# Four GNN layers on one core: a new VectorE order in the last pass, more gathers ahead in layer 0, later scatters in layer 2

### Which function is being tuned?

```python
edge_index = jnp.stack([src, dst])
x = _layernorm(x + L0(x, edge_index, edge_attr_128))   # edge MLP, segment_sum to src, node MLP, batch norm
x = _layernorm(x + L1(x, src, dst))                    # mean of neighbours, one linear
x = _layernorm(x + L2(x, edge_index, edge_type_8))     # 8 relation matrices, sum / degree by dst, relu
x = _layernorm(x + L3(x, edge_index))

# L3, the layer of the last pass
mask = sigmoid(relu(xc @ W1[:d] + xn @ W1[d:] + b1) @ W2 + b2)[:, 0]
w = mask / (segment_sum(mask, row)[row] + 1e-09)
agg = segment_sum(w[:, None] * xn, row)
out_emb = where((deg > 0)[:, None], 0.5 * x + 0.5 * agg, x)
return relu(out_emb @ Wl + bl)
```

### Which lines change?

In layer 0's edge pass 19 groups are gathered ahead in place of 16, the gathered rows of each end have 8 buffers in place of 4, and the merged sums have 20 buffers in place of 17. In layer 2's edge pass the scatter follows three groups behind the gather in place of two, with 4 buffers of sums in place of 3; layer 1 keeps its lag of 2. In the last dense pass VectorE makes y(t-4) at the start of iteration t; before, that came after the embedding of t-1, near the end.

```diff
 def edges0(nc, m, a):
-    ahead = 16
+    ahead = 19
...
-        mg = Merge(st, m, m.key_src, m.lidx_src, m.off_src, m.table[0], D, True, 17)
-        gx = [st.ring(f"gx{s}", 4, [P, T, D]) for s in range(2)]
-        gx_in = [st.slots(f"gx{s}_in", 4) for s in range(2)]
+        mg = Merge(st, m, m.key_src, m.lidx_src, m.off_src, m.table[0], D, True, 20)
+        gx = [st.ring(f"gx{s}", 8, [P, T, D]) for s in range(2)]
+        gx_in = [st.slots(f"gx{s}_in", 8) for s in range(2)]
...
-                if j == 0 and g >= 4:
-                    pool.wait_ge(*turned.at(2 * (g - 4) + s + 1))
-                pool.indirect_dma_start(out=gx[s][g % 4][0:n, j, :], out_offset=None, in_=a["x"][:, :],
+                if j == 0 and g >= 8:
+                    pool.wait_ge(*turned.at(2 * (g - 8) + s + 1))
+                pool.indirect_dma_start(out=gx[s][g % 8][0:n, j, :], out_offset=None, in_=a["x"][:, :],
...
 def edges12(nc, m, a, layer):
-    lag = 2
+    lag = layer + 1
...
-            mg = Merge(st, m, m.key_dst, m.lidx_dst, m.off_dst, m.table[2], AW, True, 3)
+            mg = Merge(st, m, m.key_dst, m.lidx_dst, m.off_dst, m.table[2], AW, True, 4)
...
         @block.vector
         def _(dve):
             for t in range(U + 8):
+                if 0 <= t - 4 < U:
+                    u = t - 4
+                    n = rows_of(u)
+                    dve.wait_ge(*z_mm.at(u + 1))
+                    if u >= 2:
+                        dve.wait_ge(*y_turned.at(u - 1))
+                    nc.vector.scalar_tensor_tensor(y[u % 2][0:n, :, :], wide(zp[0:n, :]), 0.0, xs[u % 8][0:n, :, :],
+                                                   ALU.max, ALU.add).then_inc(*y_part.up())
                 if t < U:
                     n = rows_of(t)
                     dve.wait_ge(*tb_in.at(t))
...
                     nc.vector.tensor_tensor(emb[u % 2][0:n, :, :], part[u % 2][0:n, :, :], kept[u % 2][0:n, :, :], ALU.add
                                             ).then_inc(*emb_done.up())
-                if 0 <= t - 4 < U:
-                    u = t - 4
-                    n = rows_of(u)
-                    dve.wait_ge(*z_mm.at(u + 1))
-                    if u >= 2:
-                        dve.wait_ge(*y_turned.at(u - 1))
-                    nc.vector.scalar_tensor_tensor(y[u % 2][0:n, :, :], wide(zp[0:n, :]), 0.0, xs[u % 8][0:n, :, :],
-                                                   ALU.max, ALU.add).then_inc(*y_part.up())
```

More of the change, by code:

```diff
@@ L412, in landed @@
             n = len(tiles_of(g))
-            sig = gx_in[s].sems[g % 4]
-            eng.wait_ge(*sig.at(16 * (T * (g // 4) + n)))
+            sig = gx_in[s].sems[g % 8]
+            eng.wait_ge(*sig.at(16 * (T * (g // 8) + n)))
         @block.tensor
@@ L434, in turns @@
                     for j, n in enumerate(tiles_of(g)):
-                        last = nc.tensor.transpose(turn[s][:, j * P:j * P + n], gx[s][g % 4][0:n, j, :], m.ident[0:n, 0:n])
+                        last = nc.tensor.transpose(turn[s][:, j * P:j * P + n], gx[s][g % 8][0:n, j, :], m.ident[0:n, 0:n])
                     last.then_inc(*turned.up())
```

### What does the profiler show before the change?

The page is one execution under the profiler, slowest core; times in us unless marked ns, Lnnn a source line. Parts: engine busy times, 40 slices in busy tenths (PEclk is TensorE's granted clock), DMA queues, the critical chain, the costliest instruction groups (busy, mean ns, idle before and its releaser), DMA issues. The chain is left out here.

```text
span 3312.8 us, 37920 instructions
## 1 busy us (share of the span) xinstructions
PE 2110.8 (64%) x14181; PEld 1883.5 (57%) x14181; DVE 1485.1 (45%) x2454; ACT 842.0 (25%) x1388; POOL 1702.5 (51%) x1188
## 2 busy tenths in 40 slices
PE   3991433978873445675677769994445436666665
PEld 3880322547773445575577769993434326666665
DVE  4550111864441121598455538882111125555554
ACT  0120111742220000464000025652111112222222
POOL 4644886000005778565577744445777764333331
PEclk9995766989996666898899989997677667777777
DMA  5999433968875653797566558753333344444431
GB/s 168 353 328 354 68 56 54 379 266 304 309 263 190 154 152 62 283 388 273 163 167 172 129 166 281 276 205 80 61 61 58 55 126 135 135 135 135 135 107 56
DMA packets 224308, 599.92 MB, mean 181 GB/s; under 512 B 33412, under 2 KB 88020, under 8 KB 215680
## 3 DMA queue, kind: packets, MB, share of 16 engines
q1 hardware_dynamic: 148992, 532.84, 44.7%
q0 software_dynamic: 75136, 64.66, 13.3%
HBM read 337.29 MB, written 260.09 MB: 180 GB/s over the span
## 5 line engine op out<-in xcount | busy, mean ns | idle before, releaser
L319 POOL DMA_INDIRECT table<-e_sums,all_lidx_src x294 | 467.2, 1589 | 176.7 <-issue 83.5
L290 PE MATMUL pair<-e_msg,e_same 128*128 128x132 f32 (+2 forms) x1944 | 316.1, 332 | 44.1 <-issue 39.1
L290 PEld LDWEIGHTS pair<-e_msg,e_same 128*128 128x128 f32 (+1 forms) x1944 | 305.1, 244 | 60.7 <-issue 58.1
L789 POOL DMA_INDIRECT e_gx<-x,all_ids_dst x98 | 96.6, 986 | 469.9 <-POOLq L547 440.3
L1023 DVE TENSOR_REDUCE d_ss<-d_sq 128x8 f32<-128x1024 f32 (+1 forms) x147 | 178.6, 1215 | 317.8 <-ACT d_sq L1016 317.8
L1385 POOL TENSOR_TENSOR d_kept<-d_xs,d_keep 128x1024 f32<-128x1024 f32 (+1 forms) x49 | 134.8, 2752 | 325.1 <-DVE d_inv L1464 325.1
L257 DVE SCALAR_TENSOR_TENSOR e_same<-e_krow,all_key_src,all_mask 128x128 f32<-128x128 f32 (+4 forms) x294 | 142.2, 542 | 177.4 <-PE pair L290 99.1
L1236 POOL TENSOR_TENSOR d_part<-d_tb,d_inv 128x1024 f32<-128x1024 f32 (+1 forms) x49 | 133.8, 2732 | 153.5 <-DVE d_inv L1309 153.5
L1067 PEld LDWEIGHTS pair<-all_w_self,d_xf 128*128 128x128 f32 (+1 forms) x1568 | 207.0, 192 | 7.2
L1067 PE MATMUL pair<-all_w_self,d_xf 128*128 128x128 f32 (+1 forms) x1568 | 207.7, 276 | 0.0
L302 ACT COPY e_sums<-pair 128x264 f32<-128x264 f32 (+1 forms) x196 | 64.6, 380 | 535.8 <-PE pair L290 517.9
(11 more groups left out here) (192 smaller groups left out, 4810.0 us busy)
## 6 DMA issues: line engine op xcount, KB each, us to landing
table<-all_zero SPq DMA_DIRECT2D x66, 1188.0 KB
d_tb<-table SPq DMA_DIRECT2D x144, 528.0 KB, 5.7
x<-d_xo SPq DMA_DIRECT2D x144, 512.0 KB, 3.7
d_xs<-x SPq DMA_DIRECT2D x144, 512.0 KB, 5.1
e_xt<-in_xt SPq DMA_DIRECT2D x49, 512.0 KB, 7.5
d_xt<-in_xt SPq DMA_DIRECT2D x49, 512.0 KB, 5.4
table<-e_z SPq DMA_DIRECT2D x48, 512.0 KB, 5.2
d_tb<-table SPq DMA_DIRECT2D x48, 512.0 KB, 5.7
```

The source lines that it names most:

```text
L290: last = nc.tensor.matmul(m.bank[j // 2][0:n, (j % 2) * w:(j % 2) * w + w], self.same[g % 2][0:sizes[i], i, j * P:j * P + n], self.msg[g % ...
L319: pool.indirect_dma_start(out=self.table[:, :], out_offset=index(self.lidx[0:n, c:c + 1]), in_=self.sums[g % self.depth][0:n, j, :], in_of ...
L789: pool.indirect_dma_start(out=gx[g % 4][0:n, j, :], out_offset=None, in_=m.x[layer][:, :], in_offset=ids_at(ids, g, j, n)).then_inc(*gx_in ...
```

### What were the times without the change?

| what | value |
|---|---|
| median of 3 runs | 3309.36 us (3302.26 to 3316.78) |
| profiled execution | 3314.87 us, span 3312.8 us |
| TensorE matmul busy | 2110.8 us (64%) |
| VectorE busy | 1485.1 us (45%) |
| ScalarE busy | 842.0 us (25%) |
| GpSimd busy | 1702.5 us (51%) |
| granted TensorE clock, mean | 0.82 |
| d_y of the last pass (L1479), first and last start | 2735.6 us and 3289.6 us |

### What was predicted before the run?

The prediction took a ring through VectorE, ScalarE and TensorE to bound the last pass, and VectorE after the change. Its terms, 211 + 20 + 15 = 246 us, gave 3309 - 246 = 3063 us; it predicted 3060 us, range 3020 to 3115.

### Faster or slower?

New time over old: 0.914, so faster.

The kernel after takes 3025.19 us (median; 3018.23 to 3030.01), the kernel before 3310.4 us (3302.26 to 3316.78) beside it: a ratio of 0.914, with a 95% interval of 0.911 to 0.917. That is 285 us less. The profiled execution took 3023.51 us, with a span of 3021.4 us.

A forecast was written before the change was run, and what follows sets the result against it.

The forecast's parts named there:

- the ring: Last pass: y waits for the row sum, that for ScalarE's square, TensorE's next product for y; 11.40 us a unit.
- layer 2's 15 us: Layer 2's edge pass: a third group of distance removes GpSimd's steady waits for copied sums, about 29 us; 15 us taken.
- The last pass: 211 us: Last dense pass: with y at the front, a unit takes 7.0 us, 48 times 4.4, about 211 us less.
- the new bound: Last pass after the change: VectorE's four full-tile operations, small ones and delays on GpSimd's tiles, 7.0 us a unit.
- The way to the other side: Last pass: early y delays GpSimd's products, closing the ring at 12 us a unit, about 3325 us; chance of slower 0.02.
- Layer 0: 20 us: Layer 0's edge pass: 24 more gathers, 30 us, run before the base tiles are stored; part is lost, 20 us gained.

### Why was the prediction right: the ring was the cause, and its gain was larger than forecast?

The forecast was 3060 us, faster, in a range of 3020 to 3115 us; the time is 3025.19 us. Two errors partly cancelled, 57 us too little for the last pass and 15 us too much for layer 2: with layer 2's 15 us as forecast, the time would have been about 3010 us, below the range. That it lies inside is in part luck.

**The main cause.** In the last pass of the kernel before, VectorE's fixed order put y behind a row sum that waits for TensorE's turn (a transpose) and centring product and for ScalarE's square, while TensorE's next product waited for y, here for 3.99 us:

```profile
2961.11 0.59 PE L1065 MATMUL pair<-all_blrows,all_ones 128*128 128x512 bf16 x1 [3.99 <-DVE d_y L1479]
```

So the steps of a unit ran one after another on three engines, 11.5 us a unit ((3289.6 - 2735.6) us over 48), with VectorE busy for 104 of 200 us. The change takes y out of that ring. With this change alone the kernel took 3047.23 us, 262.5 of the 285 us. Two more kernels place the cause: with y just ahead of the sum a unit took 5.81 us and the kernel 3020.97 us, with y just behind it 9.99 us and 3214.22 us. What counts is on which side of the waiting sum y stands, not how far forward.

**The last pass: 211 us were forecast, 268 came.** This is the term that was mis-sized. I took 11.40 - 7.0 us a unit; measured were 11.54 and 6.00 ((2995.2 - 2707.3) us over 48). VectorE is the engine that I had named as the new bound, and it is: 200.00 busy of 200 us. But I added its durations up. In the 6.11 us from 2899.64 to 2905.75 their sum is 6.75 us, near the 7.0 us that I took, and still they fit into 6.11 us, since each operation starts about 0.1 us before the one ahead of it has ended (y starts at 2899.64, lasts 1.21, and the next starts at 2900.77).

**The clock came along with it, and its share is not separated.** TensorE's product of one unit, first row product to last weight product, took 3.87 us in the kernel before (2961.11 to 2964.98) and 2.37 us after (2901.00 to 2903.37). The granted clock was 0.79 on average in the old pass, where TensorE stood 4 us a unit waiting for y, and 1.00, its upper level, in the new, where it waited 0.2 us. The clock followed the order: with y just behind the sum it was 0.84, with y just ahead of it 1.00. But no run has the new order at the old clock, so how much of the 5.5 us a unit is the clock's stays open. An estimate from two stretches of 200 us, before from 2768 us and after from 2735 us: TensorE's work was 7.7 us a unit (133.84 of 200 us, at 11.54 us a unit) and is 5.9 us (193.54 of 200, at 6.11 us). By this estimate TensorE would have been the bound at the old clock, above VectorE's 6.11 us and above my 7.0. So the forecast needed a rise of the clock that it did not name; the dense pass of layer 2 that it had beside it, 5.75 us a unit, ran at 1.00 (2000 to 2200 us).

**The way to the other side did not happen.** I feared that the early y would delay VectorE's small operations, for which GpSimd's two products of the next unit (d_kept and d_part) wait, so that the ring would close through GpSimd at 12 us a unit. GpSimd does bear on the new unit: d_has, the first of the small operations, takes 1.45 us and ends at 2902.22, where GpSimd's second product ends (2902.19). With y behind d_has that was 0.73 us and the unit 5.81 us in place of 6.00. The difference is 0.2 us a unit, not the 5 us (12 against 7) that I feared.

**Layer 0: 20 us were forecast, 19.7 came** at its last scatter. Of 24 gathers of 1.25 us, 30 us, that now run ahead of the first scatter, 9.6 us went into longer waits for the scatters' landing (45.4 us in place of 35.8). But I had the place wrong: the gathers did not fill the time in which GpSimd stands waiting for the base tiles, which was 21.77 us and is 22.63 us. They took the room of the waits for turns (33.7 us before, none after), which the 8 buffers removed. The scatters start, as before, when the base tiles are stored, at 254.8 us against 255.2.

**Layer 2: 15 us were forecast, and no gain is shown.** The stage took 358.1 us in place of 359.5, and over all traces with the same VectorE order it took 356.6 and 359.5 us with the old lag and 356.4 to 359.0 us with the new one. This step failed. I took GpSimd's waits for copied sums, 0.6 us in most groups, as something that one more group of distance removes; 44.8 of the 46.9 us stayed. The sums come from a second ring, 13.35 us in most groups of both kernels: TensorE's messages 7.4 us, then VectorE's copy of them and the index arithmetic 0.9 us, then VectorE's masks of the next group (one per relation) 4.9 us, for which TensorE's next messages wait. VectorE in the kernel after, timeline:

```profile
1721.01 0.69 DVE L857 COPY e_msg<-pair 128x512 f32<-128x512 f32 x1 [5.61 <-PE pair L810]
...
1721.92 4.94 DVE L868 SCALAR_TENSOR_TENSOR e_masked<-e_kind,e_xf 128x512 f32<-128x512 f32 x8
...
1734.37 0.69 DVE L857 COPY e_msg<-pair 128x512 f32<-128x512 f32 x1 [5.61 <-PE pair L810]
```

The kernel before has the same pair at 1744.13 and 1757.48 us, 13.35 us apart. I had said that TensorE and VectorE were nearly as busy; what I missed is that they work one after the other. The longer lag only moved TensorE's wait, from the gathered rows to the masks. Its waits for masks in layer 2, before and after:

```profile
PE pair L810 <- DVE e_masked L868: 13.5, 9, 3.1
```

```profile
PE pair L810 <- DVE e_masked L868: 53.4, 25, 2.9
```

With the masks put ahead of the copy, the stage took 349.0 us, 9.1 us less than the kernel after, and GpSimd's wait for sums fell from 44.8 to 12.6 us. Yet the first 20 groups took as long as before (275.2 us against 273.1), because GpSimd's own gathers and scatters got longer (225.3 us in place of 213.8); the gain lies in the last four groups (39.2 us against 51.1). So the ring is why the wait stayed, but it does not set the pace alone: GpSimd's own stream is as long, and which of the two set it in the kernel before stays open.

### What carries over to other kernels?

Where every engine goes through its steps in a fixed order and none is busy all the time, look for a ring: follow one buffer from its reader back to its next writer, and see which operations that have nothing to do with it stand in between on an in-order engine. An operation that frees a single buffer belongs ahead of the next long cross-engine wait; on which side of that wait it stands was worth 4.2 us a unit here, while its exact place ahead of the wait was worth 0.2. A small steady wait on one engine, the same in every round, may be the echo of a ring elsewhere: before buying distance for it, check that no chain through other engines has the same period. Then check how long the engine's own instructions are without the wait, since here they took up what the wait gave back.

### What did the runs show of the hardware?

VectorE and GpSimd hold each other up for whole instructions in this pass, and the lengths add up. The embedding, with two inputs in SBUF, takes 1.17 us where it starts ahead of GpSimd's d_kept, and d_kept then takes 2.77 us; where d_kept started first, in the kernel with y just behind the row sum, it took 1.90 us and the embedding 2.05 us: d_kept ended at 2904.51, and 2904.51 + 1.17 = 2905.68 is about the embedding's end at 2905.59. d_has on the table's tile is held too: it took 1.45 us beside GpSimd's second product, and 0.73 us in the kernel with y just ahead of the row sum, where it met only the end of the first, each time ending within 0.03 us of that product. y and the scaling, which take one of their inputs from PSUM, took 1.21 us beside the same products. The Trainium skill, "SBUF — State Buffer", section "Who interferes with whom", says that VectorE and GpSimd share one port pair, that it is held for a whole instruction, and that a VectorE instruction with two SBUF inputs meets a GpSimd instruction that reads SBUF there. The rows of the embedding and d_kept agree with it, in both directions. d_has has a single input in SBUF, so that sentence does not speak of it; the rows show that it was held, not by what.
